# A decoder layer on eight cores: one mixed set of score matmuls issued as two sets

### What is the reference?

```python
x = x + self_attn(layernorm(x), Wq, Wk, Wv, Wo)          # softmax over the last 64 keys
x = x + cross_attn(layernorm(x), ctx, mask, ...)         # scores + mask * -100, softmax over 77 keys
x = x + mix(layernorm(x), W_r, W_k, W_v, mu_r, mu_k)     # sigmoid(r) * (relu(k)**2 @ W_v)
```

### Which lines change?

One call of `scores` held two cross maxima tiles (row groups 2 and 3) and two self exponential tiles (row groups 0 and 1), interleaved. It becomes two calls, the maxima first. Banks, matmuls, and the order of the two tiles of each kind are the same, and so are the programs of VectorE and ScalarE.

```diff
             scores(("M", 1, 0, 0, 0, 6), ("M", 1, 0, 0, 1, 4))
-            scores(("M", 1, 0, 0, 2, 0), ("E", 0, 3, 0, 0, 3), ("M", 1, 0, 0, 3, 2), ("E", 0, 3, 0, 1, 1))
+            scores(("M", 1, 0, 0, 2, 0), ("M", 1, 0, 0, 3, 2))
+            scores(("E", 0, 3, 0, 0, 3), ("E", 0, 3, 0, 1, 1))
             scores(("E", 0, 3, 1, 0, 5), ("E", 0, 3, 1, 2, 7), ("E", 0, 3, 1, 1, 6), ("E", 0, 3, 1, 3, 4))
```

### What did one profiled run look like?

How to read it: one execution, slowest core, us unless ns; L and a number is a source line. 1 busy time by engine, 2 the same in 40 slices (tenths; PEclk the granted TensorE clock), 3 DMA queues, 4 the chain that set the end, 5 groups by cost and what they waited for, 6 DMA issues and landing times.

```text
span 119.9 us, 4900 instructions; the slowest of 8 cores (117.0 to 119.9 us)
## 1 busy us (share of the span) xinstructions
PE 110.2 (92%) x1878; PEld 67.4 (56%) x1878; DVE 75.4 (63%) x237; ACT 66.3 (55%) x142; POOL 41.0 (34%) x94
## 2 busy tenths in 40 slices
PE   4899878999998998999999999999999999999890
PEld 0238535455764655674375455653354766789780
DVE  5776999980898305798522519798418425686742
ACT  4958613349426768344036596245975888733330
POOL 4365599560095222026000360530600263312200
PEclk9999999999999999999756999999999999999999
DMA  2664011000000000000000000000000000000113
GB/s 56 168 142 85 19 50 39 11 5 0 5 5 0 5 5 3 5 0 5 0 5 0 0 5 0 8 0 3 0 5 0 0 5 0 0 0 5 44 44 87
DMA packets 5377, 2.47 MB, mean 21 GB/s; under 512 B 1144, under 2 KB 5356, under 8 KB 5356
## 3 DMA queue, kind: packets, MB, share of 16 engines
q1 hardware_dynamic: 5212, 2.11, 7.0%
q10 hardware_dynamic: 144, 0.07, 0.2%
HBM read 1.65 MB, written 0.53 MB: 18 GB/s over the span
## 4 chain that ended last, share of the span: by engine, by line
PE 66%; DVE 15%; issue 7%; DMA 3%; POOL 3%; ACT 1%; SPq 1%; POOLq 1%; DVEq 1%; ACTq 0%
PE bank L514 12%; PE bank L453 8%; PE bank L442 7%; PE bank L403 6%; PE bank L383 4%; DVE neg_max L1398 4%; DMA x<-x 3%; PE bank L427 3%; PE bank L279 3%; PE bank L528 3%; PE bank L548 3%; DVE xn L1363 3%; PE bank L395 2%; PE bank L302 2%; PE bank L375 2%
## 5 line engine op out<-in xcount | busy, mean ns | idle before, releaser
L1398 DVE TENSOR_REDUCE neg_max<-bank 128x4 f32<-128x384 f32 (+1 forms) x64 | 29.0, 509 | 12.2 <-PE bank L403 7.6
L1048 ACT ACTIVATE probs<-bank 128x512 f32<-128x512 f32 x32 | 17.0, 603 | 13.8 <-PE bank L442 13.8
L1053 ACT ACTIVATE probs<-bank,mask_cols 77x512 f32<-77x512 f32 x32 | 19.6, 681 | 5.9 <-PE bank L461 5.9
L514 PE MATMUL bank<-probs,v_heads 128*32 128x128 f32 (+1 forms) x512 | 18.1, 276 | 0.0
L514 PEld LDWEIGHTS bank<-probs,v_heads 128*32 128x32 f32 (+1 forms) x512 | 12.8, 109 | 6.5 <-issue 6.1
L889 POOL TENSOR_SCALAR kq_heads<-kq,head_mask 128x256 f32<-128x256 f32 x16 | 7.5, 485 | 16.7 <-ACT kq L1013 16.7
L442 PE MATMUL bank<-kq_heads,kq 32*32 32x384 f32 (+2 forms) x256 | 13.0, 460 | 0.0
L871 POOL TENSOR_SCALAR kq_heads<-kq,head_mask 128x256 f32<-128x256 f32 x24 | 11.2, 493 | 3.7 <-ACT kq L981 3.7
L898 POOL TENSOR_SCALAR spreads<-moments 128x2 f32<-128x2 f32 x12 | 2.7, 222 | 27.6 <-DVE moments L1354 27.5
L453 PE MATMUL bank<-kq_heads,ck 32*77 32x512 f32 x64 | 9.9, 617 | 0.3 <-DVE neg_max L1398 0.3
L881 POOL TENSOR_SCALAR ck_heads<-ck,head_mask 128x154 f32<-128x154 f32 x16 | 6.1, 402 | 10.7 <-ACT ck L1005 10.7
(11 more groups left out here) (120 smaller groups left out, 191.3 us busy)
## 6 DMA issues: line engine op xcount, KB each, us to landing
x<-x SPq DMA_DIRECT2D x4, 128.0 KB, 3.7
y<-x SPq DMA_DIRECT2D x4, 128.0 KB, 1.8
ctx<-ctx SPq DMA_DIRECT2D x4, 77.0 KB
w_raw<-L_attn_Wq ACTq DMA_DIRECT2D x1, 64.0 KB, 2.2
wT<-L_attn_Wk SPq DMA_DIRECT2D x1, 64.0 KB, 2.2
wT<-L_attn_Wv SPq DMA_DIRECT2D x1, 64.0 KB, 3.9
w_raw<-L_xattn_Wq SPq DMA_DIRECT2D x1, 64.0 KB, 2.9
w_raw<-L_xattn_Wk SPq DMA_DIRECT2D x1, 64.0 KB, 2.8
```

Of the source, the lines that this page charges most:

```text
L514: last = nc.tensor.matmul(dst[32 * c:32 * c + 32, T * (2 * b + half):T * (2 * b + half) + T], v_heads[s][p % 2][0:KEYS[s], b, I * r + i, : ...
L1048: nc.scalar.activation(dst[:, b, r, :], src[:, :], ACT.Exp).then_inc(exp_done, 1)
L1053: nc.scalar.activation(dst[0:TC, b, r, :], src[0:TC, :], ACT.Exp, bias=mask_cols[:, c:c + 1])\
L1398: nc.vector.tensor_reduce(neg_max[:, unit_no[s, p], r, b, :], bank_of["max", s, p, b, r][:, 0:I * keys].rearrange("p (i k) -> p i k", i=I) ...
```

### How fast was the old version?

| | |
|---|---|
| time, median of 3 runs | 121.32 us (121.28 to 122.41) |
| the profiled execution's own time | 121.83 us |
| its span (core 0, the slowest) | 119.9 us |
| spans of the eight cores | 117.0 to 119.9 us |
| TensorE (PE) busy | 110.2 us, 92% |
| VectorE (DVE), ScalarE (ACT), GpSimd (POOL) busy | 63%, 55%, 34% |
| chain that ended last | PE 66%, DVE 15% |

### What did the forecast say?

TensorE was taken to bound the kernel where the change acts. From 121.32 us, 1.25 + 2.9 = 4.15 us came off, giving 117.2 us; 0.3 us for new waits made it 117.5 us, range 116.2 to 119.9 us.

### What happened to the run time?

The kernel now needs 4.0% less time.

The kernel takes 116.70 us after the change (median; 116.12 to 117.49), against 121.37 us for the kernel before on the same chip: a ratio of 0.960, with a 95% interval of 0.952 to 0.968.

A forecast was written before the change was run, and what follows sets the result against it.

The forecast's parts named there:

- both parts of the gain: TensorE around the mixed set: 1.25 us from splitting it, and 2.9 us from the slowest core keeping full clock.
- The saving at full clock: Mixed set on core 7: 3.04 us less 1.79 us for the same pieces standing alone, saving about 1.25 us.
- the banks of the two maxima were free: At the mixed set, banks 0 and 2 of the maxima were taken to be free by then; no size given.
- The clock: Core 0 falls to half clock at the mixed set, ending 2.9 us later; most cores should keep full clock after.
- That the clock falls because little runs in the array: The mixed set's sparse stretch was said to bring core 0's fall to half clock, 2.9 us.
- The 0.3 us for new waits of TensorE: 0.3 us added to the time for TensorE's new waits on exponentials now asked for earlier.
- That VectorE could not use the maxima earlier anyway: VectorE gets the maxima of the split set earlier than it can use them; no size given.
- The way to the other side: Two-bank sets fill half the row groups; another clock fall would give 123.0 us; chance 0.03 of over 1% slower.

### Why was the prediction right, and what was mis-sized?

The prediction was 117.5 us and the time 116.7 us. The direction held, and so did both parts of the gain: matmuls that no longer follow one another, and a clock that most cores keep. One term of the sum was too small, and a smaller one had the wrong sign.

**Main cause.** The undivided call made TensorE change between tiles of 32 rows by 128 columns and of 32 by 32 at nearly every matmul of two steps, and each change kept the next matmul from running beside the last. At full clock the stretch of TensorE's work around the call, from the pair of maxima ahead of it to the output projection behind the following exponentials, took 5.55 us before and 3.49 us after, 2.06 us less. Some 1.75 us of that are the changes of shape; 0.31 us are a wait for a PSUM bank, told below. And before the change most cores lost clock (115 of 160 core executions; in the profiled one seven of eight cores, in that stretch), after it none of 32. With the mixed call left in its old order, but its two maxima written as four blocks of 32 columns so that the shape never changed inside it, the kernel took 116.32 us, no slower than the split, and no core lost its clock: the shape, not the mixing, is the cause. The Trainium skill, page "TensorEngine Tiling (Array Packing)", section Tiling Modes, says "Changing tiling mode (not just tile) drains the TensorE"; the traces agree, with 0.22 to 0.32 us from start to start where the shape changed in the kernel before, and 0.01 us or less between the alternating mask and window matmuls of the kernel with one shape.

**The saving at full clock was forecast as 1.25 us and was 2.06 us; this is the term that was mis-sized**, in two ways. The prediction took the time from the first matmul of the mixed call to the first of the next call, 3.04 us, and subtracted what the same pieces took elsewhere, 0.65 and 1.14 us.

- The two sides do not end at the same point of the work. Before the change the next call began 0.27 us after the first score matmul of the mixed call's two exponentials, before all of these had been issued; the 1.14 us reach past all of them. Up to that first score matmul the call took 2.77 us before and 1.05 us after: 1.72 us less. From there to the projection it took 2.13 us before and 2.10 us after, so next to nothing was won there.
- A wait was put at nothing. The prediction saw that the banks of the two maxima were free, but the mixed call asked for all four of its banks before its first matmul, and ScalarE was still copying out of one of them, bank 1. So the call began 0.65 us after the pair of maxima ahead of it; the split begins 0.34 us after that pair, beside it. With all four tiles kept in one call, but listed as two maxima and then two exponentials, the 0.65 us stayed, though no shape changes there: the wait cost 0.31 us.

Together that is 1.72 + 0.03 + 0.31 = 2.06 us.

**The clock was forecast to give 2.9 us on the slowest core, with most cores at full clock, and that was right in kind and near in size.** Over all recorded executions of the kernel before beside the experiments, the cores that kept a mean clock of 0.994 or more took 115.8 us (median of 45), those at 0.973 or less 118.9 us (median of 66): 3.1 us apart. After the change all 32 kept it, and took 113.8 us. What counts is the slowest core of each execution: 119.3 us before, 3.5 us over the cores at full clock, and 114.8 us after, 1.0 us over them. So the clock gave 3.5 - 1.0 = 2.5 us, and with the 2.0 us between the cores at full clock that is 4.5 us of the 4.67 us measured. The forecast's 2.9 us were thus 0.4 us too many and made up for half of the 0.8 us missing above; as far as that goes, the closeness of the total is luck.

**That the clock falls because little runs in the array** fits the runs, but is not shown for the sparse stretch itself. The four kernels without the many changes of shape (the split in either order, one call with like behind like, the mixed call in one shape) kept the clock in all 128 core executions. The kernel after the change with a pause of TensorE put between the two new calls, 2.34 us at full clock in the stretch, has no more changes of shape, and yet it took 121.06 us and fell on 62 of 80 core executions: too little work is enough for the fall. The Trainium skill, page "TensorE: Matmul & The Clock Gate", Part 1, has the clock halved unless recent activity of TensorE releases it; the rows agree, 1.00 through the pause on core 0 and 0.51 behind it. Four dense filler matmuls inside the mixed call did not stop the fall (122.40 us, 19 of 32 core executions), though they left sparse microseconds too. So it stays open what it would take to hold the clock there, and whether the sparseness alone brings the fall before the change.

**The 0.3 us for new waits of TensorE had the wrong sign.** After the change ScalarE had emptied bank 1 at 55.81 us on core 7, 0.59 us before the first matmul of the exponentials at 56.40, so no wait for it was new; the split took the 0.31 us wait above away.

**That VectorE could not use the maxima earlier anyway** fits: with the exponentials issued first the kernel took 117.00 us, 0.3 us from the split, while TensorE's stretch alone was 0.56 us longer.

**The way to the other side**, a further fall of the clock because two-bank calls fill only half of the row groups, did not come about: no core's mean clock was under 0.995 in any recorded execution after the change.

### What carries over to other kernels?

When small matmuls are packed into tiles of the array, issue all of one tile shape before the next, across neighbouring calls too; where kinds must be mixed, write them in one shape, even if that takes four times as many matmuls. Split a call that asks for all its banks at once where some of them come free earlier: that was 0.31 us here. Look at the count of matmuls per microsecond and not only at the busy share, and reckon with a half clock behind a sparse stretch on the slowest of eight cores: here 2 us at full clock came to 4.7 us of kernel time.

When a saving is worked out from pieces that stand elsewhere, end both sides at the same point of the work, and look at every bank that a call waits for, not only at those of its first tiles.

### What did the runs show of the hardware that was not expected?

A core reads as 100% busy in the profile while it starts only 4 to 10 matmuls in a microsecond, and its clock can fall to half in that state (1.00, 0.73, 0.50 in three successive microseconds on core 0 before the change) as it does behind a true pause (1.00 to 0.51). Whether it falls differs from core to core with the same program: before the change 115 of 160 core executions lost clock, while core 7 of the execution shown kept 1.00 with 10 and 5 matmuls in these microseconds.
